# Folding a second attention's values in three pieces, with two weight splits moved to GpSimd

## The diff under test

The folding of the values is written into `acc_ps` instead of a bank of `up_ps`, in three pieces: products 0 to 2 with the bias row ahead of the turn of the rows (two `warm` products stood there), product 3 behind that turn (one `warm` stood there), products 4 to 7 behind the scores. The residual row of the second tile no longer waits for the copy of the folded values. In the mixed part one `warm` product stands ahead of the first turn, the second tile's residual row moves ahead of the second turn, and the first unit's value products move ahead of the third turn. Two low splits of the up weights move from VectorE, behind its product for the fourth unit, to GpSimd: the first chunk and the scaling of the second ahead of its probability products, the subtraction of the second behind them.

```diff
-        LO_ENGINE = [["PPDP", "PPPP", ""], ["DDDPP", "DDDPP", "PPDDD"]]
+        LO_ENGINE = [["PPDP", "PPPP", ""], ["DDDPP", "PPDPP", "PPDDD"]]
...
             mm.then_inc(fold_k_mm, 1)
-            warm(2)
+            def values_fold(pairs):
+                for k in pairs:
+                    rows, c = slice(64 * (k % 2), 64 * (k % 2) + 64), k // 2
+                    mm = pe.matmul(acc_ps[rows, c * P:(c + 1) * P], v1_pair[:, k, :, :].rearrange("p h j -> p (h j)"), wo1[:, k, :],
+                                   start=True, stop=(k > 0))
+                    if k == 0:
+                        pe.matmul(acc_ps[0:2 * KEYS, 0:P], ones_row[:, P - KEYS:P + KEYS], rows_sb[:, P:2 * P], start=False, stop=True)
+                return mm
+
+            pe.wait_ge(y_done, TILES)
+            pe.wait_ge(kv_done, 4)
+            pe.wait_ge(ld_wo1, 16)
+            values_fold(range(0, 3))
             turn_rows("l1", lat_bank)
-            warm(1)
+            values_fold(range(3, 4))
...
-            for k in range(8):
...
-            mm.then_inc(fold_v_mm, 1)
+            values_fold(range(4, 8)).then_inc(fold_v_mm, 1)
...
                 if t == 0:
                     pe.wait_ge(exp1_done, 3)
-                else:
-                    pe.wait_ge(fold_v_done, 1)
...
             rows_before(0)
+            warm(1, m_ps[:, 1, :])
             turn1(0)
+            rows_before(1)
             turn1(1)
-            rows_before(1)
+            values1(0)
             turn1(2)
-            values1(0)
             turn1(3)
             values1(1)
...
-                if u == UNITS - 1:
-                    act.wait_ge(fold_v_mm, 1)
-                    act.activation(fold_v[:, :, :], up_ps[:, 0, :].rearrange("p (c d) -> p c d", c=4), ACT.Copy).then_inc(fold_v_done, 1)
+            act.wait_ge(fold_v_mm, 1)
+            act.activation(fold_v[:, :, :], acc_ps[:, :].rearrange("p (c d) -> p c d", c=4), ACT.Copy).then_inc(fold_v_done, 1)
...
-            split_low(dve, 1, 1, 0, wlo_dve)
-            split_low(dve, 1, 1, 1, wlo_dve)
...
             inverse_sigma("l1")
+            split_low(pool, 1, 1, 0, wlo_pool)
+            scale_weights(pool, 1, 1, 1)
...
+            less_high(pool, 1, 1, 1, wlo_pool)
             inverse_sigma("f1")
```

More of the change, by code:

```diff
@@ L665, in _ @@
                           start=True, stop=True).then_inc(score1_mm, 1)
-            pe.wait_ge(kv_done, 4)
-            pe.wait_ge(ld_wo1, 16)
-            for k in range(8):
[L670 to L674, removed]
-            mm.then_inc(fold_v_mm, 1)
+            values_fold(range(4, 8)).then_inc(fold_v_mm, 1)
             def values1(u):
```

## The computation

```python
x = x + L0_xattn(layernorm(x), ctx)          # 16 heads of 8
x = x + L0_ffn(layernorm(x))                 # 32 routed experts and a shared one
x = x + L1_xattn(layernorm(x), ctx)          # 16 heads of 64, 32 keys; the change acts here
x = x + L1_ffn(layernorm(x))                 # 4 live experts, 2 chosen per row

def L1_xattn(latents, context):              # latents (b, n, 128), context (b, 32, 128)
    lat, ctx = layernorm(latents) * ln_l_w + ln_l_b, layernorm(context) * ln_c_w + ln_c_b
    q = lat @ Wq                             # 16 heads x 64
    k, v = split(ctx @ Wkv)
    attn = softmax(clip(q @ k.T * 64**-0.5, -11, 11))
    return (attn @ v) @ Wo + bo
```

## The kernel as it stood

| What | Before |
|---|---|
| Time, median of 3 runs | 89.9 us (89.09 to 91.7) |
| Profiled execution, its own time / its span | 90.03 us / 88.5 us |
| Busy share of the span: PE, DVE, ACT, POOL | 89%, 67%, 58%, 61% |
| Folding of the keys starts on PE | 46.78 us |
| First turn of the normalised rows starts | 49.30 us |
| First score product starts | 50.30 us |
| Folding of the values starts | 52.19 us |
| Norm after the attention starts (DVE) | 56.88 us |
| First gate product of the second feed-forward | 61.39 us |

### Its profile

One profiled execution on the slowest core, in us unless ns is written; L12 is line 12 of the kernel. 1 busy time (PEld: TensorE's weight loads), 2 busy tenths in 40 slices (PEclk: granted clock), 3 DMA queues, 4 the chain that ended last, 5 costly groups with the idle time before them and its releaser, 6 DMA issues.

```text
span 88.4 us, 2332 instructions; the slowest of 8 cores (87.2 to 88.5 us)
## 1 busy us (share of the span) xinstructions
PE 78.8 (89%) x619; PEld 58.7 (66%) x619; DVE 59.3 (67%) x175; ACT 51.2 (58%) x110; POOL 54.1 (61%) x63
## 2 busy tenths in 40 slices
PE   2999894978998999999998999979998999999960
PEld 1447772732786878888786668735866877768940
DVE  2284969784577599889726298654679969975410
ACT  2317923477699899200077447895969395854400
POOL 6031357897999996895003035089999296899900
PEclk9999999999999999999999999999999999999999
DMA  0979998999997200890690000000000000000001
GB/s 9 259 193 242 299 315 279 334 316 324 331 349 296 93 0 0 265 386 13 189 438 26 0 0 0 0 0 7 0 0 4 0 11 0 0 0 0 7 0 59
DMA packets 3102, 11.14 MB, mean 126 GB/s; under 512 B 489, under 2 KB 1042, under 8 KB 2578
## 3 DMA queue, kind: packets, MB, share of 16 engines
q1 hardware_dynamic: 2946, 10.84, 37.3%
q10 hardware_dynamic: 144, 0.15, 0.6%
HBM read 10.86 MB, written 0.13 MB: 124 GB/s over the span
## 4 chain that ended last, share of the span: by engine, by line
PE 67%; DVE 13%; issue 9%; ACT 4%; POOL 2%; DVEq 1%; ACTq 0%; POOLq 0%
PE acc_ps L582 10%; PE up_ps L555 6%; PE acc_ps L398 5%; PE up_ps L557 5%; PE up_ps L556 5%; PE acc_ps L590 3%; PE acc_ps L592 2%; PE acc_ps L591 2%; PE up_ps L468 2%; PE m_ps L428 2%; PE m_ps L569 2%; DVE probs L978 2%; POOL rstd_f L1263 2%; PE up_ps L671 2%; PE gate_ps L527 2%
## 5 line engine op out<-in xcount | busy, mean ns | idle before, releaser
L329 POOL TENSOR_TENSOR w_raw<-w_raw,weight_scale 128x512 f32<-128x512 f32 (+1 forms) x13 | 15.2, 1173 | 0.8 <-ACT w1hi L752 0.8
L1307 POOL TENSOR_TENSOR hid_lo<-wkv_sb,hid_hi 128x512 f16<-128x512 f32 x10 | 12.1, 1237 | 3.0 <-ACT hid_hi L816 3.0
L1142 DVE SCALAR_TENSOR_TENSOR wkv_sb<-up_ps,silu 128x512 f32<-128x512 f32 (+1 forms) x12 | 7.8, 662 | 3.0 <-PE up_ps L557 3.0
L816 ACT ACTIVATE hid_hi<-wkv_sb 128x512 f16<-128x512 f32 x10 | 6.3, 628 | 5.5 <-DVE wkv_sb L1142 5.5
L582 PE MATMUL acc_ps<-wkv_sb,w_raw 128*128 128x256 f32 x38 | 9.5, 384 | 0.0
L336 POOL TENSOR_TENSOR w0lo<-w_raw,w0hi 128x512 f16<-128x512 f32 (+1 forms) x7 | 8.6, 1226 | 0.9
L398 PE MATMUL acc_ps<-zeros 128*128 128x512 f16 (+1 forms) x29 | 9.1, 442 | 0.0
L752 ACT ACTIVATE w1hi<-w_raw 128x512 f16<-128x512 f32 (+1 forms) x15 | 8.7, 646 | 0.0
L336 POOL TENSOR_TENSOR w1lo<-w_raw,w1hi 128x640 f16<-128x640 f32 (+1 forms) x6 | 8.2, 1364 | 0.9
L582 PEld LDWEIGHTS acc_ps<-wkv_sb,w_raw 128*128 128x128 f32 x38 | 6.7, 190 | 1.1 <-issue 0.3
L317 DVE SCALAR_TENSOR_TENSOR w1lo<-w_raw,w1hi 128x512 f16<-128x512 f32 x9 | 7.2, 819 | 0.0
(11 more groups left out here) (283 smaller groups left out, 217.8 us busy)
## 6 DMA issues: line engine op xcount, KB each, us to landing
w_raw<-w_gate SPq DMA_DIRECT2D x1, 1408.0 KB, 16.9
w_raw<-w_up SPq DMA_DIRECT2D x1, 1408.0 KB, 5.8
w_raw<-w_down SPq DMA_DIRECT2D x1, 1408.0 KB, 5.7
wkv_sb<-wkv SPq DMA_DIRECT2D x1, 1024.0 KB, 9.7
w_raw<-w_gate SPq DMA_DIRECT2D x3, 256.0 KB, 6.1
w_raw<-w_up SPq DMA_DIRECT2D x1, 576.0 KB, 11.3
w_raw<-w_down SPq DMA_DIRECT2D x1, 576.0 KB, 13.5
w_raw<-w_up SPq DMA_DIRECT2D x2, 256.0 KB, 11.8
```

What stands on the lines that cost most here:

```text
L329: engine.tensor_tensor(raw[:, cols], raw[:, cols], weight_scale[:, :].broadcast_to((P, cols.stop - cols.start)), ALU.mult).then_inc(scaled, 1)
L1142: done = dve.scalar_tensor_tensor(hid[:, r, 0:w], factor, COMB * (SW if n in FLOAT_STEPS else 1.0), silu[:, step_of(n)[1], 0:w], op0=ALU.m ...
L1307: pool.tensor_tensor(hid_lo[:, n % RING, :], hid[:, n % RING, :], hid_hi[:, n % RING, :], ALU.subtract).then_inc(lo_done, 1)
```

## Measured

Run time went up by 1.6%.

The changed kernel takes 91.23 us (median of 4 runs, 91.12 to 91.61) against 89.93 us before, now also over 4 runs: a ratio of 1.0161, with a 95% interval of 1.0103 to 1.0218. It is slower by more than its measurement is uncertain; whether by over 2% the interval leaves open. Medians here are over all runs, while ratios leave out slow executions, so the two do not divide exactly. The profiled execution took 91.22 us with a span of 89.7 us on its slowest core.

A forecast was written before the change was run, and what follows sets the result against it. TensorE and the probabilities' chain run side by side, with TensorE losing before the change. Values ending near 57.1 instead of 57.7 us, against the first piece's 0.1 to 0.2 us, gave 0.4 to 0.6 us less: 89.4 us (88.6 to 90.5).

The forecast's parts named there:

- The splits: Low splits moved to GpSimd: three operations take 3.6 us in a 4.19 us gap; the fourth has room before the next norm.
- GpSimd, slowed by sharing with VectorE: Rival: early piece delays the turn, GpSimd starts the probabilities 1 us late, kernel takes 90.5 us; no separate chance given.
- The first piece: Ahead of the rows' turn: about 0.9 us replaces 0.59 us of warm-up, which may delay the turn 0.1 to 0.2 us.
- The values folded sooner: Behind the scores: four products remain, freeing about 0.9 us, so the folded values' copy starts near 53.2 us, not 54.10.
- The tail: After VectorE's last probabilities (55.45 us): turn, copy and value products, about 1.6 us; values end near 57.1 us, not 57.7.

## Looking back

### Why the prediction was wrong

The forecast was 89.4 us, 0.5 us less than before, because the earlier folding of the values would bring the value products forward and the moved splits would cost nothing. Measured were 91.23 us. From the norm statistics ahead of the second attention to the first gate product behind it, the kernel before took 14.66 us and the changed one 15.76. The 1.10 us more are 0.88 for a collision of GpSimd with VectorE, 0.37 for the first piece, and -0.15 that the new order gives. The span of the shortest core rose by the same 1.1 us (87.0 to 88.1); the rest of the 1.30 us by which the whole time grew lies outside this stretch.

- **The splits: wrong, and the main cause.** The step said that on GpSimd three operations fit into an idle gap and that the fourth "has room before the next norm". They did fit in GpSimd's own time. But the fourth, a subtraction of 1.16 us, started 0.01 us before VectorE's product for the last unit of probabilities, and that product took 1.43 us instead of 0.43, ending 0.28 us after the subtraction. TensorE's fourth turn waited 0.82 us for it. With the subtraction held back until the product was done, and nothing else altered, the product took 0.42 us and the kernel 90.06 us. With the splits on GpSimd as the only change, the product again took 1.43 us and the kernel 90.89 us, against 89.94 us before in the same comparison.

  The Trainium skill states the mechanism in "SBUF — State Buffer", section "Who interferes with whom": a VectorE instruction with two inputs in SBUF contends with a GpSimd instruction that reads SBUF, and "Issue order, not op shape, decides who blocks." The trace agrees: the product reads two tiles in SBUF, GpSimd came first by the profile, and VectorE lost 1.00 us. The runs show the delay and what removes it; that two SBUF inputs are the reason is the Trainium skill's account.

- **The sign was in the profile before.** VectorE's fourth clip started at 53.11 us, beside a GpSimd product that ran from 52.83 to 53.45, and took 0.48 us; the three other clips took 0.27 to 0.29. Two of them in the kernel before:

```profile
52.60 0.27 DVE L1165 TENSOR_SCALAR probs<-probs 128x256 f32<-128x256 f32 x1
...
53.11 0.48 DVE L1165 TENSOR_SCALAR probs<-probs 128x256 f32<-128x256 f32 x1
```

The prediction weighed the moved operations against GpSimd's idle time alone and named "GpSimd, slowed by sharing with VectorE" as its rival, with probabilities 1 us late, at 90.5 us. It was VectorE that was stopped, and at the last product: GpSimd stood idle for 1.26 us ahead of its first product, until VectorE's inverse was done, and the product took 0.62 us as in the kernel before.

- **The first piece: mechanism right, size wrong.** The term was 0.1 to 0.2 us of delay for the turn of the rows. It measured 0.34 us at the turn and 0.37 us at the scores. Three products and the bias row began at 48.71 us and let the turn start only at 49.80: 1.09 us, where about 0.9 were reckoned. The first product and the bias row behind it took 0.36 us each. In the kernel before, 0.25 us of waiting for the normalised rows stood ahead of the turn, which took up a part of the longer piece:

```profile
49.30 0.30 PE L428 MATMUL m_ps<-late_sb,xn_l 128*128 128x128 f32 x1 [0.25 <-DVE xn_l L926]
```

Without the first piece, and with the splits on VectorE, the first gate product came 0.37 us sooner.

- **The values folded sooner: right.** About 0.9 us were to come free ahead of the copy of the folded values. Counted from the norm statistics, the copy started at 6.60 us instead of 7.38, although the scores were 0.37 us later; without the first piece it started at 6.24.

- **The tail: wrong.** The step said that VectorE's last product would set the end and that a turn, a copy and value products, 1.6 us in all, stand behind it. In the new order with the splits on VectorE, 2.1 us stood behind that product (54.74 to 56.83 us), and TensorE was not waiting for it: it waited 0.39 us for GpSimd's second product and then had 2.9 us of turns and value products in one row. From the first score to the last value product, TensorE had no gap in the kernel before, 7.37 us; in the new order without the first piece it was busy for 6.74 of 7.23 us. So its busy time fell by 0.63 us, but 0.49 us of that became waiting. With both the collision and the first piece's delay away, 0.15 us were left to the first gate product. None of the variants came out faster than the kernel before in whole time: 90.06 us with the added wait, 90.17 us with the splits back on VectorE, 89.94 us before.

- **A cost that hid another.** With the first piece left out, the splits still on GpSimd and the subtraction held back, the first gate product came only 0.13 us sooner, not 0.37. The first clip then met GpSimd's scaling and took 0.53 us instead of 0.29. In the changed kernel the first piece had moved the clip to 52.09 us, and the scaling ended at 52.10.

### What to carry to other kernels

Before work is moved into GpSimd's idle time, lay VectorE's timeline beside it: a GpSimd operation that reads SBUF can hold a VectorE operation until it ends. Here a start 0.01 us ahead cost the product 1.00 us and the chain 0.88 us, and a wait on VectorE's product ahead of the moved operation took that away (91.23 to 90.06 us). When TensorE work is pulled forward off a chain that runs beside another, look at which input TensorE waits for next; what it frees beyond that is idle time.

### What the runs showed of the hardware

VectorE's clip, one input in SBUF and its output in SBUF, took 0.27 to 0.29 us alone and 0.47 to 0.53 us when it started well inside a GpSimd product or scaling; it then ended 0.14 to 0.15 us after GpSimd did. The one that started 0.01 us before a scaling ended took 0.29 us. The reductions beside it took 0.36 to 0.42 us whether GpSimd worked or not, as in the kernel before, where GpSimd was idle at the first of these and busy at the second:

```profile
51.95 0.42 DVE L1172 TENSOR_REDUCE row_sum<-probs 128x8 f32<-128x256 f32 x1
...
53.85 1.21 POOL L1318 TENSOR_TENSOR probs<-probs,row_inv 128x256 f32<-128x256 f32 x2 [0.40 <-DVE row_inv L1176]
...
54.21 0.40 DVE L1172 TENSOR_REDUCE row_sum<-probs 128x8 f32<-128x256 f32 x1
```

The Trainium skill's "SBUF — State Buffer", section "Who interferes with whom", has the same division: `tensor_scalar`, which the clip is, can enter a mode that takes the shared ports, and reductions on trn2 cannot. The trace agrees in what was stretched and what was not; that the clip ran in such a mode no run shows. In the stretched cases GpSimd came first and kept its time: the subtraction took 1.15 to 1.16 us with and without VectorE waiting.
